# Wq·Wk as an FP32 product ahead of the first layers, with a new order of steps

### What does this kernel compute?

```python
# L0, L2, L3: one expert of three for each sequence
h = gelu(x @ W_down[role] + b_down[role])
y = x + h @ W_up[role] + b_up[role]
x = layernorm(y) * gamma[role] + beta[role]

# L1
q, k, v = x @ Wq, x @ Wk, x @ Wv
attn = softmax(q @ k.T * 256 ** -0.5)
attn_out = (attn @ v) @ Wp + bp
cms_out = gelu(attn_out @ cW1 + cb1) @ cW2 + cb2 + one_hot(codes)
modifier = gelu(concat(attn_out, cms_out) @ mW1 + mb1) @ mW2 + mb2
x = clip(x + cms_out + modifier, 0, 1)
```

### Which lines change?

MN.0 joins WHOLE: it waits until Wq and Wk have landed and multiplies them with four FP32 matmuls, and mn.0 and mn.1 are not split. A place of the landing buffer that held one of them is free again once MN.0 is done. ScalarE asks for mn.0 and mn.1 first, then x.0 and adp.01; before, mn.2 came first, then x.0 and adp.01. MN.0 stands between WARM.7 and WARM.4; before, it came behind U.01, and there was one WARM.12. The rest of the order, the splits and the engines of some bias steps (RB) are new too. The steps from the first to Y.0 and the last ones are shown; those between are the same set in another order.

```diff
 SCHEDULE = """
-RB.00 mn.2 WARM.12 BC.0 D.00 mn.1 BC.1 adp.00 x.1 D.01 mn.0 RB.01 U.00 mn.3 N.00 U.01 adp.02 MN.0 T.00 x.2
-D.02 BC.2 N.01 MN.1 RB.02 w.0 Y.0 T.01 U.02 S.0 N.02 Y.1 E.0 V.0 S.1 T.02 V.1 PT.0 E.1 x.3 adp.01 w.1 Y.2 A.0
...
+adp.00 mn.1 WARM.7 RB.00 MN.0 BC.0 mn.0 WARM.4 D.00 mn.3 x.1 BC.1 U.00 N.00 RB.01 D.01 adp.02 mn.2 U.01 T.00
+BC.2 N.01 adp.01 RB.02 D.02 MN.1 Y.0 T.01 w.0 U.02 x.2 S.0 N.02 Y.1 adp.03 BC.3 E.0 V.0 x.0 S.1 T.02 V.1 PT.0
...
-RT.21 MOD.24 G.30 MOD.25 Z.30 RB.32 D.32 ZT.0 ZT.1 END.0 END.1 U.32 DT.20 DT.21 UT.20 UT.21 D.31 F.32 NT.20
-NT.21 G.32 U.31 TT.20 TT.21 F.31 RT.30 G.31 DT.30 RT.31 DT.31 UT.30 UT.31 FT.30 FT.31 GT.30 GT.31
+H2B.25 H2B.26 H2B.27 MOD.24 D.32 Z.30 MOD.25 ZT.1 END.0 ZT.0 END.1 U.32 DT.20 DT.21 UT.20 UT.21 D.31 F.32
+NT.20 NT.21 G.32 U.31 TT.20 TT.21 RT.30 DT.30 RT.31 DT.31 F.31 G.31 UT.30 UT.31 FT.30 FT.31 GT.30 GT.31
 SPLITS = """
-AP mn.3 w.1 adp.03 w.4 w.3 w.7 w.9 w.12 x.0 w.18 adp.30
-AV adp.01 w.6 adp.21 w.13
-PV mn.2 mn.1 adp.20
-VP adp.00 x.3 w.5 w.8 w.16 w.10 adp.22 w.15
-VV mn.0 adp.32
+AP adp.00 mn.3 adp.02 x.0 w.4
+AV w.6 w.18 adp.23
+PV w.12 adp.30
+VP mn.0 x.2 w.1 x.3 w.10 adp.21 w.8 w.15 w.14 w.17 adp.20
+VV mn.1 w.9 w.7 w.16 w.11 w.13 adp.31
 BIAS_ON = """
-A RB.00 RB.32 RT.30 RT.31
-V RB.21
+A RB.01 RB.20 RB.30 RT.30 RT.31
+V RB.03 RB.21 RB.32 RB.22
 WHOLE = """
-D.00 D.01 D.02 D.23 D.31 D.33
+D.00 D.01 D.02 D.23 D.31 D.33 MN.0
+def whole_product(i):
+    return f"MN.{i}" in WHOLE_OF
-EARLY = "mn.2 x.0 adp.01"
+EARLY = "mn.0 mn.1 x.0 adp.01"
+        if kind == "mn":
+            return whole_product(i // 2)
...
+                elif kind == "MN" and whole_product(i):
+                    for j in (2 * i, 2 * i + 1):
+                        t.wait_ge(*landed(("mn", j)))
+                    for it in range(KF):
+                        for kd in range(KF):
+                            ins = t.matmul(bank("MN", i)[:, it, :],
+                                           source(("mn", 2 * i))[:, kd * V + it * P:kd * V + (it + 1) * P],
+                                           source(("mn", 2 * i + 1))[:, kd * V:(kd + 1) * V],
+                                           start=(kd == 0), stop=(kd == KF - 1))
+                    ins.then_inc(pe["MN"], 1)
```

More of the change, by code:

```diff
@@ L53 @@
 SCHEDULE = """
-RB.00 mn.2 WARM.12 BC.0 D.00 mn.1 BC.1 adp.00 x.1 D.01 mn.0 RB.01 U.00 mn.3 N.00 U.01 adp.02 MN.0 T.00 x.2
-D.02 BC.2 N.01 MN.1 RB.02 w.0 Y.0 T.01 U.02 S.0 N.02 Y.1 E.0 V.0 S.1 T.02 V.1 PT.0 E.1 x.3 adp.01 w.1 Y.2 A.0
-PT.1 BC.3 S.2 adp.03 A.1 w.4 RB.03 w.2 w.6 w.5 V.2 D.03 H1.00 w.8 E.2 CB.0 w.16 H1.01 H1.02 w.3 H1.03 H1.04
-w.7 H1.05 CMS.00 w.10 adp.21 U.03 adp.22 CMS.01 CMS.02 N.03 PT.2 CMS.03 CMS.04 H1.06 w.11 w.9 w.12 H1.07
-CMS.05 CE.0 T.03 H2A.02 CMS.06 CMS.07 H2A.01 x.0 H2A.04 H2A.00 Y.3 H2B.00 w.13 H2B.01 H2B.02 w.15 H2A.03
@@ L59 @@
[L59 to L63, removed]
@@ L64 @@
-H2A.22 H2B.17 RB.22 H2B.20 H2A.21 Z.20 H2A.23 MOD.16 Z.21 MOD.17 H2B.21 H2B.22 H2A.24 adp.23 adp.33 H2B.23
-MOD.20 D.22 D.30 U.22 U.30 RT.20 H2A.27 F.30 MOD.21 N.22 H2B.24 MOD.22 H2B.25 H2A.26 T.22 H2B.26 H2B.27 MOD.23
-RT.21 MOD.24 G.30 MOD.25 Z.30 RB.32 D.32 ZT.0 ZT.1 END.0 END.1 U.32 DT.20 DT.21 UT.20 UT.21 D.31 F.32 NT.20
-NT.21 G.32 U.31 TT.20 TT.21 F.31 RT.30 G.31 DT.30 RT.31 DT.31 UT.30 UT.31 FT.30 FT.31 GT.30 GT.31
+adp.00 mn.1 WARM.7 RB.00 MN.0 BC.0 mn.0 WARM.4 D.00 mn.3 x.1 BC.1 U.00 N.00 RB.01 D.01 adp.02 mn.2 U.01 T.00
@@ new lines @@
+BC.2 N.01 adp.01 RB.02 D.02 MN.1 Y.0 T.01 w.0 U.02 x.2 S.0 N.02 Y.1 adp.03 BC.3 E.0 V.0 x.0 S.1 T.02 V.1 PT.0
+E.1 w.5 w.4 Y.2 w.1 A.0 PT.1 S.2 x.3 A.1 RB.03 w.2 V.2 D.03 w.10 CB.0 H1.00 H1.01 H1.02 w.6 adp.21 U.03 w.3
+w.9 E.2 H1.03 H1.04 CMS.00 H1.05 w.8 CMS.01 CMS.02 N.03 w.7 CMS.03 H1.06 CMS.04 T.03 w.15 w.16 H2A.00 CMS.05
+H1.07 CMS.06 H2A.01 w.11 CMS.07 H2A.02 w.13 H2A.03 w.12 CE.0 w.14 Y.3 H2B.00 H2B.01 S.3 E.3 w.18 H2A.04 adp.22
+w.17 H2B.02 MOD.00 PT.2 H2A.07 H2B.03 MOD.01 H2B.04 PT.3 H2A.05 H2B.05 A.2 V.3 H2A.06 MOD.02 adp.20 H2B.06
@@ new lines @@
+H2B.07 MOD.03 A.3 MOD.04 MOD.05 Z.01 Z.11 Z.10 MOD.06 MOD.07 Z.00 ZC.0 adp.30 H1.10 H1.11 H2A.12 D.20 H1.12
+ZC.1 RB.21 w.19 CMS.10 H1.13 CMS.11 RB.20 D.21 H1.14 CMS.12 CMS.13 U.20 N.20 adp.32 U.21 H1.15 adp.31 CMS.14
+RB.31 H2A.11 N.21 H1.16 H1.17 CMS.15 T.20 CMS.16 CMS.17 H2A.20 H2A.10 H2A.13 H2A.14 CE.1 H2B.10 H2B.11 H2B.12
+RB.32 H2B.13 H2A.15 H2A.17 MOD.10 MOD.11 H2B.14 H2B.15 MOD.12 H2A.16 H2A.22 MOD.13 H2B.16 MOD.14 H2A.25 RB.30
+MOD.15 H2B.17 H2B.20 T.21 Z.20 H2A.24 adp.33 adp.23 H2A.21 Z.21 ZC.2 MOD.16 H2A.23 MOD.17 H2B.21 RB.22 H2B.22
@@ L68 @@
+MOD.20 D.22 H2B.23 H2A.26 U.22 D.30 N.22 MOD.21 MOD.22 U.30 F.30 MOD.23 RT.20 T.22 H2B.24 G.30 RT.21 H2A.27
+H2B.25 H2B.26 H2B.27 MOD.24 D.32 Z.30 MOD.25 ZT.1 END.0 ZT.0 END.1 U.32 DT.20 DT.21 UT.20 UT.21 D.31 F.32
+NT.20 NT.21 G.32 U.31 TT.20 TT.21 RT.30 DT.30 RT.31 DT.31 F.31 G.31 UT.30 UT.31 FT.30 FT.31 GT.30 GT.31
 """
@@ L182, in pe_count @@
         return 2 if kind == "D" else 6
+    if kind == "MN" and whole_product(i):
+        return 4
     return i[1] if kind == "WARM" else {"BC": 2, "D": 6, "U": 10, "T": 4, "PT": 4, "MN": 12, "Y": 12, "V": 12, "S": 12, "A": 12,
@@ L709, in tile_bias_ready, with used_up @@
                     eng.wait_ge(*half_turned(tt, kf))
-        def used_up(i):
+        def used_up(piece):
+            kind, i = piece
+            if kind == "mn":
+                return pe["MN"], i // 2 + 1
             l, b = i
@@ L741, in load @@
                 if place_before[piece] and untouched(place_before[piece]):
-                    sp.wait_ge(*used_up(place_before[piece][1]))
+                    sp.wait_ge(*used_up(place_before[piece]))
                 elif place_before[piece]:
```

### Where does the old version spend its time?

One profiled execution on the slowest core, in us unless ns is written; L12 is line 12 of the kernel. 1 busy time (PEld: TensorE's weight loads), 2 busy tenths in 40 slices (PEclk: granted clock), 3 DMA queues, 4 the chain that ended last, 5 costly groups with the idle time before them and its releaser, 6 DMA issues.

```text
span 184.2 us, 3139 instructions
## 1 busy us (share of the span) xinstructions
PE 176.4 (96%) x1084; PEld 156.2 (85%) x1084; DVE 103.6 (56%) x267; ACT 101.0 (55%) x206; POOL 51.9 (28%) x71
## 2 busy tenths in 40 slices
PE   5999999999999999999999999999999999999990
PEld 4698998998888888888888888888999999999750
DVE  0258779967648154465134495155572037847894
ACT  0526679499986176378164274229563436275370
POOL 4144510767529700376000004011000202200712
PEclk9999999999999999999999999999999999999997
DMA  5948440044535661260000000000000000001022
GB/s 128 315 158 259 139 154 0 11 165 122 138 89 167 187 210 64 61 170 1 0 0 0 4 0 2 0 2 4 2 0 0 4 0 0 4 0 57 0 76 99
DMA packets 7823, 12.84 MB, mean 70 GB/s; under 512 B 1136, under 2 KB 2176, under 8 KB 7808
## 3 DMA queue, kind: packets, MB, share of 16 engines
q1 hardware_dynamic: 7368, 11.84, 20.8%
q10 hardware_dynamic: 440, 0.80, 1.6%
HBM read 11.59 MB, written 1.05 MB: 69 GB/s over the span
## 4 chain that ended last, share of the span: by engine, by line
PE 84%; DVE 7%; DMA 2%; ACTq 2%; ACT 1%; issue 1%; POOL 0%; DVEq 0%; POOLq 0%
PE ring L1350 50%; PE acc L1609 12%; PE acc L1632 11%; DMA gb<-in_expert_rows 2%; PE ring L1440 2%; PE ring L1472 2%; PE ring L1455 2%; ACTq L868 1%; PE ring L1389 1%; DVE res L1334 1%; PE ring L1445 1%; DVE res L1315 1%; PE ring L1459 1%; DVE bn L1253 1%; DVE bn L1106 1%
## 5 line engine op out<-in xcount | busy, mean ns | idle before, releaser
L1350 PE MATMUL ring<-attn,w 128*128 128x512 f32 (+1 forms) x240 | 47.4, 347 | 0.0
L882 ACT ACTIVATE hidden<-ring,sv 128x512 fp32r<-128x512 f32 (+1 forms) x40 | 24.3, 607 | 41.9 <-PE ring L1350 26.2
L1189 DVE TENSOR_TENSOR hidden<-ring,hidden 128x512 fp32r<-128x512 f32 (+1 forms) x40 | 23.3, 584 | 38.1 <-ACT ring L883 38.0
L1350 PEld LDWEIGHTS ring<-attn,w 128*128 128x128 f32 x240 | 39.2, 189 | 5.6
L823 POOL TENSOR_TENSOR w<-raw,w 128x512 fp32r<-128x512 f32 x19 | 22.9, 1212 | 22.8 <-DVE w L1071 16.9
L1350 PE MATMUL ring<-cms,w 128*128 128x256 f32 (+1 forms) x144 | 25.0, 320 | 0.0
L1609 PE MATMUL acc<-hidden,w 128*128 128x512 f32 x96 | 23.6, 392 | 0.0
L1632 PE MATMUL acc<-hidden,w 128*128 128x256 f32 (+1 forms) x132 | 23.5, 323 | 0.0
L883 ACT ACTIVATE ring<-ring,sv 128x512 f32<-128x512 f32 (+1 forms) x40 | 23.1, 577 | 0.0
L1350 PEld LDWEIGHTS ring<-cms,w 128*128 128x128 f32 x144 | 21.0, 191 | 1.6
L1632 PEld LDWEIGHTS acc<-hidden,w 128*128 128x128 f32 x132 | 19.7, 190 | 1.8
(11 more groups left out here) (148 smaller groups left out, 261.0 us busy)
## 6 DMA issues: line engine op xcount, KB each, us to landing
raw<-in_weights SPq DMA_DIRECT2D x23, 256.0 KB, 3.7
raw<-in_adapters SPq DMA_DIRECT2D x8, 256.0 KB, 2.8
gb<-in_expert_rows SPq DMA_DIRECT2D x4, 256.0 KB, 6.3
raw<-in_adapters SPq DMA_DIRECT2D x3, 261.5 KB, 3.0
res<-in_xs SPq DMA_DIRECT2D x3, 256.0 KB, 3.7
out_x<-res SPq DMA_DIRECT2D x6, 128.0 KB, 1.8
raw<-in_adapters ACTq DMA_DIRECT2D x1, 261.5 KB, 4.6
raw<-in_weights ACTq DMA_DIRECT2D x1, 256.0 KB, 2.8
```

Source lines behind the costliest of these rows:

```text
L882: a.activation(hi, src, ACT.Gelu, bias=bias).then_inc(done, 1)
L1189: v.tensor_tensor(hidden[:, m % HID_SLOTS, LO, 0:w], ring[bank_of[("H1" if phase == 0 else "H2A", i, 0)]][:, 0:w], hidden[:, m % HID_SLOTS ...
L1350: ins = t.matmul(out, l, r, start=(start and n == 0), stop=(stop and n == len(todo) - 1))
```

### How fast was the old version?

| | before |
|---|---|
| median of 3 runs | 185.94 us (185.7 to 186.31) |
| profiled execution, device time | 186.08 us |
| span of its trace | 184.2 us |
| granted TensorE clock, mean | 0.995 |
| PE busy | 176.4 us (96%) |
| DVE busy | 103.6 us (56%) |
| ACT busy | 101.0 us (55%) |
| POOL busy | 51.9 us (28%) |
| chain that ended last, PE's part | 84% |

### What was predicted before the run?

The tensor engine was taken to bound the kernel from about 15 to 165 us. D.00's later start was offset by U.00 following directly, Y.0 stayed near 18 and the rest was unchanged: 186.0 us, between 184.6 and 187.3.

### Faster or slower?

Change in run time: +0.27%.

| | before | after |
|---|---|---|
| median of 20 runs each, on the same chips | 186.01 us | 186.44 us (185.94 to 187.24) |
| ratio after to before | | 1.0027, 95% interval 1.0014 to 1.0040 |
| profiled execution, device time | 186.08 us | 186.63 us |
| span of its trace | 184.2 us | 184.5 us |
| PE busy | 176.4 us | 175.8 us |

The kernel is 0.3% slower, a little, but more than the uncertainty of the measurement. Ratios leave disturbed executions out and medians do not, so a ratio can differ a little from that of two medians.

A forecast was written before the change was run, and what follows sets the result against it.

The forecast's parts named there:

- a shorter start only counts if the engine reaches Y.0 sooner: Start of the kernel: the tensor engine sets the time from about 15 to 165 us; Y.0 stays near 18 us.
- all behind Y.0 keeps its length: Everything behind the start: the same amount of tensor work, with the reordered tail put at nothing.
- The place of the old product as idle time: Before T.00: the product's old place becomes idle, as it filled the wait for statistics; T.00 stays near 14.7 us.
- The start of D.00: Behind the moved product and four quick warm-ups: D.00 starts near 9.3 us instead of 7.71.
- an earlier full pace: Matmuls at the start: full pace before about 7.8 us moves T.00 forward by up to 1 us, giving 184.9 us.
- U.00 1.7 us behind D.00: U.00 directly after D.00: up matmuls need about 1.7 us instead of 3.2, so begin again near 11 us.
- The late mn.2: Strongest way to slower: mn.2 asked for later, its split ahead of U.01's statistics; MN.1 and T.01 late, 187.2 us.

### Why was the prediction right in its outcome, and where a step was wrong?

The prediction was 186.0 us, between 184.6 and 187.3, with about equal chances for the three outcomes. The kernel took 186.44 us against 186.01 us, ratio 1.0027 (1.0014 to 1.0040).

**The main cause: Y.0 did not begin sooner, since the product cost nothing where it stood.** The prediction said that a shorter start only counts if the engine reaches Y.0 sooner, and that it would not, since the old product filled the wait of T.00 for the statistics of the first sequence. Y.0 began at 18.30 us instead of 18.01. With ten of the twelve matmuls left out of the old kernel, PE stood idle 1.34 us in front of T.00, and the time was that of the kernel before (ratio 0.9991, 0.9960 to 1.0021). This is why 1.78 us of matmuls taken out of that place, in a kernel that is 96% busy on PE, brought nothing. That all behind Y.0 keeps its length, which the prediction put down without a measurement, holds in the profiled executions:

| kernel | Y.0 begins | span | difference |
|---|---|---|---|
| before | 18.01 | 184.2 | 166.2 |
| with the change | 18.30 | 184.5 | 166.2 |
| old kernel, ten of the product's matmuls left out | 18.31 | 184.5 | 166.2 |
| change, bias rows copied ahead of the product's split | 18.26 | 184.5 | 166.2 |
| change, without the second warm-up | 17.65 | 183.8 | 166.2 |
| change, both of these | 17.99 | 184.2 | 166.2 |
| change, product back in its old place | 19.27 | 185.5 | 166.2 |
| the move of the product in the old order | 21.12 | 188.7 | 167.6 |

The last one is the only one whose granted clock fell below 1.00 between 5 and 150 us (0.66 from 20 to 25 us).

**The place of the old product as idle time: right in the old order only.** In the changed kernel PE was busy 4.08 us between 10 and 15 us instead of 4.85, but T.00 had only 0.22 us of idle time in front of it: D.01 and U.01 now stand between U.00 and T.00 and fill most of the wait. The idle time, 0.91 us, lay in front of U.00. T.00 came at 14.88 instead of 14.68.

**The start of D.00: wrong in size.** The prediction put it at 9.3 us, since the product's eight records would run mostly at half pace until 7.8, as in the profile before. It was 8.43. The weight loads of the product took 331 ns for the first and about 190 for the others, so full pace began near 5.5 us in this execution, and the product took 2.10 us instead of about 3. The assumption that the moment is fixed was the error: in four other kernels with the same seven warm-ups in front, the product took 1.98, 3.01, 2.89 and 3.40 us, one execution each. The prediction had also said that an earlier full pace would bring T.00 up to 1 us forward and the time to 184.9 us. The earlier full pace came, and the gain did not, by the next step.

**U.00 1.7 us behind D.00: the step that failed.** The prediction followed only the chain of D.00 and its gelu, and put the wait for the bias sum at nothing, without a word on it. In the changed kernel the up matmuls began at 11.23, 2.8 us behind D.00, because the bias sum came later still. The product's high part on ScalarE waited for the table load (until 7.79), its low part on the vector engine for that, the copy of the bias rows stood behind it in that engine's order and began at 9.14, and GpSimd's sum ended at 10.53, while PE stood idle 0.91 us. The 1.7 us itself was well sized: where the bias rows came first and the product was slow, the up matmuls began 1.66 us behind D.00. An early D.00 (8.43 where the prediction had 9.3) and a late bias sum cancelled, and the up matmuls came at 11.23 where the prediction had 11. That the forecast of 186.0 us lies so near is in this part luck, and its range of 2.7 us is wide beside an effect of 0.4 us. Y.0 came at 18.30 instead of 18.01; this 0.29 us is the 0.3 us of the span.

**The chain through D.00 and the one through the bias rows hold Y.0 back together, as taking both out shows.** With the bias rows copied ahead of the product's split alone, the kernel took 186.13 us (ratio 0.9999, 0.9976 to 1.0022). With the second warm-up out alone it took 186.51 us (1.0028, 1.0006 to 1.0050). With both it took 185.73 us, faster than the kernel before (0.9965, 0.9949 to 0.9980). In the profiled executions each alone leaves the other as the later of the two: the bias sum with the warm-up out (1.05 us of idle time in front of U.00), D.00 at 9.33 with the sum freed, where the product took 3.01 us. This shows what the changed kernel can gain (0.6% in the ratio), not that the kernel before lacked these waits: it had others in their place.

**The late mn.2: right as a danger, not met in this change, and by another way.** The prediction named it as the strongest way to a slower kernel, 187.2 us, since mn.2 is asked for late. In the changed kernel it was asked for at 9.42, and PE did not wait in front of MN.1, since the new order splits mn.2 before U.01. With the move alone in the old order, where its split stands behind U.01, the kernel took 190.47 us against 186.09: mn.2 was asked for at 9.79, but GpSimd began its split only at 17.91, MN.1 waited 1.90 us, and the granted clock fell to 0.66 in the 5 us behind it.

**Left open.** Whether the move of the product or the new order makes the 0.3% was not settled. Put back alone in the new order, the product gave a ratio of 1.0032 (1.0001 to 1.0063), as slow as the changed kernel; so the new order without the move also loses, and the ratio does not tell the two places apart. The one trace of it (the product right in front of T.00 at 16.12, without idle time, and Y.0 at 19.27) speaks for a gain by the move within the new order, but PE also ran at half pace until about 10 us there. How much of the 0.3% belongs to each of the two chains was not measured more finely than above, since the interval of the bias rows alone overlaps that of the changed kernel.

### What carries over to other kernels?

A busy engine is not a limit at every place: work that stands in front of a wait fills it, and moving it away only makes the wait visible; ask when the step behind it becomes ready, not how long the moved work is. When work moves to an earlier place, follow what it drags along on the other engines' queues. Here the split of a product put a copy of 0.17 us behind a table load of 1.28 us and two instructions of 0.58 and 0.69 us, and an exchange of two steps on one engine together with four matmuls less turned a loss of 0.3% into a gain of 0.35%.

### What did the hardware show that I had not expected?

The moment at which matmuls reach full pace differs between kernels with the same beginning on PE, seen in one execution of each. All windows of the first 10 us give a granted clock of 1.00, while the records run at two paces. The rows below give the weight loads of the first product in the changed kernel, and in the one with the bias rows copied first and the second warm-up left out: engine, operation, count, then duration in ns, least/median/most.

```profile
L1523 PEld LDWEIGHTS ring<-raw x8: 187/190/331, 4.7 to 6.6; 128*128 128x128 f32 x8
```

```profile
L1526 PEld LDWEIGHTS ring<-raw x8: 330/337/337, 4.7 to 7.7; 128*128 128x128 f32 x8
```

Both products began at 5.14 or 5.15 us behind seven identical warm-ups; one ran at full pace from its second weight load, the other at half pace to its end at about 8.5. The same twelve warm-ups took 5.49 us in the kernel before and 4.34 in the one with ten matmuls of its product left out. The warm-ups of the kernel before start 0.445 us apart ((6.9 - 2.0) / 11); later in that kernel, 144 matmuls of 512 columns (L1350) keep PE busy for 34.6 us, 0.24 us each. The Trainium skill, page "TensorE: Matmul & The Clock Gate", section "Wait — 56ns, not 53.3ns?", gives 426.7 ns from start to start at 512 columns while the array is cold; the trace agrees within 0.02 us. So work whose end starts a chain differs by up to 1.4 us in this place (1.98 to 3.40 us), and a single profile shows one case of it.

Idle time on PE was followed by slow matmuls in two places. With the product back in its old place PE was idle for 1.46 us until 6.80, and the four warm-ups that followed still took 2.08 us. That the idle time is the reason is not shown there, since the product of 3.40 us ran at half pace until about 8.5 us without any. With PE busy for only 2.86 us between 15 and 20 us, in the old order with the product moved, the granted clock of the next 5 us was 0.66, where in the kernel before, busy for all of that stretch, it stayed at 1.00.
